# A wait of TensorE moved from ahead of a tile's last transposes into the middle of its h matmuls, in a spectral convolution on one core

## Chip, core and metric

The kernel runs on one core of a Trainium2 chip. Its time is the device time in microseconds of one execution. Everything is float32.

## What is computed

The reference is one layer of a Fourier neural operator on x of shape (16, 256, 256, 64) (batch, height, width, channels): a truncated 2-D Fourier transform, a mixing of channels for each kept mode, the inverse transform, and a linear map of the channels with a residual.

```python
fft = jnp.fft.rfftn(points, axes=(1, 2))
idx1 = jnp.concatenate([jnp.arange(H - M1 // 2, H), jnp.arange(0, M1 // 2)])   # 20 rows of modes
modes = fft[:, idx1, :M2, :]                                                   # 20 columns of modes
modes = jnp.einsum('xyij,bxyj->bxyi', kernel, modes)
spec = spec.at[:, idx1, :M2, :].set(modes)
ifft = jnp.fft.irfftn(spec, s=(H, W), axes=(1, 2))
return ifft + points @ w_lin.T + points
```

## The kernel before

There are three stages. The first reads all of x once and forms the modes; the second mixes the channels; the third, from about 778 us on, reads all of x a second time and writes the output. The change touches the third stage alone.

**Tiles.** The third stage has 256 tiles: 16 images of 16 tiles each, a tile being 128 rows by 32 columns by 64 channels, 1024 KB. A tile is read into one of four slots of `ring` (L206, queue of SyncE), changed in place by the additions, and written out from the same slot (L262, the same queue). On TensorE one loop iteration (`quarter`) holds four tiles.

**TensorE's work for one tile, in program order** (`quarter`, `turn_x`, `inverse_h`, `inverse_w`, `linear`):

- it waits until the tile has been loaded (`x_in`), then turns three quarters of it into banks 0, 1 and 2: 12 transposes, L478, `turn_x(Q, t, 0..2)`
- it waits for `added`, `now_in` and `copies_in`, then turns the last quarter into bank 3: 4 transposes
- `inverse_h`: 8 matmuls of 512 columns (L500, 16 records of the trace, two for each matmul), two for each g from 0 to 3. They start the sums in banks 4 + g: g = 0 and 1 are the banks of the tile's first half, g = 2 and 3 those of its second half
- it waits for ScalarE's copies of the four turned quarters into `xt` (L606), executes a nop, and runs `inverse_w` for a later tile into banks 0 and 1 (L486, 32 records)
- `linear(0)` into banks 4 and 5 and `linear(1)` into banks 6 and 7: 64 matmuls, 128 records, L514

**VectorE's work for one tile.** A copy out of banks 0 and 1 (L691), then four additions (L697, `add_x`): banks 4 and 5 when `linear(0)` is done, banks 6 and 7 when `linear(1)` is done. Each raises `added` by one. A memset ahead of the third stage raises it by a credit, 1 in this kernel, so that a wait for `4 * n + 1` asks for all four additions of n tiles.

**The queue of SyncE** (`inverse`) does for each tile j: wait until `added` says that its four additions are done, issue its store, wait until the store of tile j - 1 has landed, and issue the load of tile j + 3 into the slot that this frees:

```python
sp.wait_ge(added, b * UNITS + 4 * (j + 1) + 1)
sp.dma_start(x_tile(out, b, j), slot(...)).then_inc(stored[j % SLOTS_3], 16)
...
sp.wait_ge(stored[before], 16 * n)
load_again(b if j2 < TILES else b + 1, j2 % TILES)
```

GpSimd prepares the operands of `inverse_w` (L312) and of `inverse_h` (L321).

Of the kernel before, what the change touches and what calls it, by code (L numbers as in the profile page):

```python
# [43 lines left out]
UNITS = TILES * TILE // UNIT  # L44
# [23 lines left out]
def spectral_conv(nc, x, k_re, k_im, w_lin, t_h, t_w, t_id, t_iw, t_ih, out):  # L68
    NB = x.shape[0]
    BH = NB // 2  # L70
    with ExitStack() as ctx:  # L71
        def sb(name, shape, dt):
            return ctx.enter_context(nc.sbuf_tensor(name, shape, dt))

        def sem(name):
            return ctx.enter_context(nc.semaphore(name))
# [41 lines left out]
        credit = sb("credit", [P, 4], F32)  # L118
# [35 lines left out]
        added = sem("added")  # L154
        stored = [sem(f"stored{s}") for s in range(SLOTS_3)]

        def slot(s):
            return ring[:, s * TILE:(s + 1) * TILE]

        def x_tile(t, b, j):  # L160

            hh, wq = j % 2, j // 2
            return t[bass.ds(b, 1), hh * P:(hh + 1) * P, wq * TILE_W:(wq + 1) * TILE_W, :].rearrange(
                "b h w c -> h (b w c)")
# [34 lines left out]
        @block.sync  # L199
        def _(sp):  # L200
            def load(b, j):
                sp.dma_start(slot(j % SLOTS), x_tile(x, b, j)).then_inc(x_in[j % SLOTS], 16)

            def load_again(b, j):
                s = SLOTS - SLOTS_3 + j % SLOTS_3
                sp.dma_start(slot(s), x_tile(x, b, j)).then_inc(x_in[s], 16)  # L206

            sp.dma_start(dft_h[:], t_h).then_inc(dft_h_in, 16)
            for j in range(SLOTS):
                load(0, j)  # L210
            for dst, src in ((ident, t_id), (dft_w, t_w)):
                sp.dma_start(dst[:], src).then_inc(tables_in, 16)
            sp.wait_ge(w_zeroed, 1)
            for e in range(2):
                sp.dma_start(w_nat[e * C:(e + 1) * C, e * C:(e + 1) * C], w_lin).then_inc(tables_in, 16)
            for dst, src in ((inv_w, t_iw), (inv_h, t_ih)):
                sp.dma_start(dst[:], src).then_inc(inv_in, 16)


            def forward(b, last):  # L220
                for t in range(TILES // 2):
                    later = t + SLOTS // 2
                    if last and later >= TILES // 2:
                        break
                    sp.wait_ge(h_done, b * (TILES // 2) + t + 1)
                    for hh in range(2):
                        if later < TILES // 2:
                            load(b, 2 * later + hh)
                        else:
                            load(b + 1, 2 * (later - TILES // 2) + hh)  # L230

            with sp.Fori(0, NB - 1) as b:
                forward(b, False)
            forward(NB - 1, True)


            def kernels(q, row):
                for t, src in enumerate((k_re, k_im)):
                    flat = src[bass.ds(row, 1)].rearrange("x y i j -> (x y i) j").rearrange("(s p) j -> p s j", p=P)
                    dst = kbuf[q].rearrange("p (s t j) -> p s t j", t=2, j=C)[:, :, t, :]  # L240
                    sp.dma_start(dst, flat).then_inc(k_in[q], 16)

            assert 2 * 2 * KN <= 2 * TILE
            sp.wait_ge(h_done, NB * (TILES // 2) - 3)
            kernels(0, 10)
            kernels(1, 0)
            with sp.Fori(1, 10) as k:
                minus_k = sp.snap(k * -1 + 10)
                sp.wait_ge(kt_group, 6 * k - 3)
                kernels(0, 10 + k)  # L250
                sp.wait_ge(kt_group, 6 * k)
                kernels(1, minus_k)

            for j in range(SLOTS_3):
                load_again(0, j)

            def inverse(b, first, last):
                for j in range(TILES):  # L260
                    sp.wait_ge(added, b * UNITS + 4 * (j + 1) + 1)
                    sp.dma_start(x_tile(out, b, j), slot(SLOTS - SLOTS_3 + j % SLOTS_3)).then_inc(  # L262
                        stored[j % SLOTS_3], 16)
                    if (first and j == 0) or (last and j + SLOTS_3 - 1 >= TILES):
                        continue
                    before = (j - 1) % SLOTS_3
                    n = TILES // SLOTS_3 * b + (j - 1) // SLOTS_3 + 1
                    sp.wait_ge(stored[before], 16 * n)
                    j2 = j + SLOTS_3 - 1
                    load_again(b if j2 < TILES else b + 1, j2 % TILES)  # L270

            inverse(0, True, False)
            with sp.Fori(1, NB - 1) as b:
                inverse(b, False, False)
            inverse(NB - 1, False, True)
            for s in range(SLOTS_3):
                sp.wait_ge(stored[s], 16 * TILES // SLOTS_3 * NB)
# [69 lines left out]
        def _(pe):  # L347
# [126 lines left out]
            def turn_x(Q, t, half):  # L474

                for q in range(4):
                    at = (SLOTS - SLOTS_3 + t) * TILE + (4 * half + q) * P
                    last = pe.transpose(bank[half][:, P * q:P * (q + 1)], ring[:, at:at + P], ident[:])  # L478
                last.then_inc(xt_done, 1)

            def inverse_w(v, first_bank):

                for cc in range(2):
                    for g in range(4):
                        for r in range(2):
                            last = pe.matmul(bank[first_bank + r][CLASS * g:CLASS * g + ROWS,  # L486
                                                                  cc * WCLASS:(cc + 1) * WCLASS],
                                             copies[HALF * r:HALF * r + MODES, v % 2, CLASS * cc:CLASS * cc + ROWS],
                                             inv_w[HALF * r:HALF * r + MODES, g * WCLASS:(g + 1) * WCLASS],
                                             start=True, stop=True, skip_group_check=True,  # L490
                                             tile_position=(HALF * r, CLASS * g))
                last.then_inc(iw_done, 1)

            def inverse_h(t):

                hh, par = t % 2, t // 2
                for g in range(4):
                    rows = slice(CLASS * g, CLASS * g + ROWS)
                    for half in range(2):
                        last = pe.matmul(bank[4 + g][half * C:(half + 1) * C, :],  # L500
                                         inv_h[rows, hh, half * C:(half + 1) * C], rows_now[rows, par, :],
                                         start=True, stop=False, skip_group_check=True,
                                         tile_position=(CLASS * g, half * C))
                last.then_inc(now_used, 1)
# [14 lines left out]
            def quarter(Q):  # L519

                for t in range(4):
                    pe.wait_ge(x_in[SLOTS - SLOTS_3 + t], 16 * (Q + 2 * NB + 1))
                    pe.wait_ge(b_in, 4 * Q + t + GROUPS)
                    for half in range(3):
                        turn_x(Q, t, half)
                    pe.wait_ge(added, 4 * (4 * Q + t) + 1)
                    pe.wait_ge(now_in, 2 * Q + t // 2 + 1)
                    pe.wait_ge(copies_in, 2 * (4 * Q + t + GROUPS + 1))
                    turn_x(Q, t, 3)
                    inverse_h(t)  # L530
                    pe.wait_ge(xt_in, 4 * (4 * Q + t) + 4)
                    pe.nop(nofuse=True)
                    inverse_w(t, 0)
                    linear(0)
                    linear(1)
# [5 lines left out]
            with pe.Fori(0, QUARTERS * NB) as Q:  # L541
                quarter(Q)
# [72 lines left out]
        def _(dve):  # L615
# [57 lines left out]
                    kernels(2 * k + 2, 0)  # L673
                take_spread(k)

            dve.memset(credit[:, 2:3], 0.0).then_inc(added, 1)
            combine(0)
            kernels(2, 0)
            step(1)
# [78 lines left out]
```

## Time and profile before

| what | value |
|---|---|
| median of 3 runs | 2293.05 us (2292.6 to 2303.97) |
| the profiled execution, its own time | 2296.01 us |
| its span, first to last instruction | 2294.2 us |
| TensorE matmul busy | 1984.4 us, 86% |
| TensorE weight load busy | 1385.0 us, 60% |
| VectorE busy | 847.3 us, 37% |
| ScalarE busy | 778.2 us, 34% |
| GpSimd busy | 222.3 us, 10% |
| moved by DMA | 819.56 MB, mean 357 GB/s |

The profiled execution took 1.8 us more than its span; that lies around the program. Busy shares are averages over the three stages. PE stands for TensorE's matmuls, PEld for its weight loads, DVE for VectorE, ACT for ScalarE, POOL for GpSimd and SPq for SyncE's queue, which issues the transfers.

### The profile page before, as it was taken

The numbers are of one execution on the slowest core, as the hardware profiler recorded it, in microseconds if no ns is written. First come the engines' busy times: TensorE is split into PE (matmuls) and PEld (weight loads), VectorE is DVE, ScalarE is ACT, GpSimd is POOL, SyncE is SP. The second block draws the span as 40 slices with busy tenths as digits, with TensorE's granted clock in tenths as the row PEclk, the third lists the DMA queues.
The fourth block names the chain that finished last, engine by engine and source line by source line (L and its number), as shares of the span: only waits on it lengthen the run. The fifth ranks groups of instructions, "written<-read, shape, count | busy, mean of one in ns | idle before, by whom it ended". The sixth has DMA issues, their size and how long they took to land. (4 is left out here: it accounts for less than half of the span.)

```text
span 2294.2 us, 126070 instructions
## 1 busy us (share of the span) xinstructions
PE 1984.4 (86%) x56797; PEld 1385.0 (60%) x56797; DVE 847.3 (37%) x1454; ACT 778.2 (34%) x1311; POOL 222.3 (10%) x669
## 2 busy tenths in 40 slices
PE   5767676767789799999999999999999999999998
PEld 1333243333368577777777777777777777777776
DVE  0001010101023344544544454455445444544454
ACT  2323232323323133333333333333333333333333
POOL 0000000000011211111111111111111111111100
PEclk8989898998989799999999999999999999999999
DMA  9999999999967399999999999999999999999998
GB/s 399 421 422 422 422 422 422 422 422 422 422 174 186 114 344 356 356 354 359 355 355 355 358 356 354 358 355 353 356 360 354 355 356 358 355 354 357 357 355 314
DMA packets 163313, 819.56 MB, mean 357 GB/s; under 512 B 64493, under 2 KB 64853, under 8 KB 64981
## 3 DMA queue, kind: packets, MB, share of 16 engines
q1 hardware_dynamic: 163285, 819.16, 95.4%
q8 instruction: 21, 0.34, 0.1%
q14 instruction: 7, 0.06, 0.0%
HBM read 550.67 MB, written 268.44 MB: 357 GB/s over the span
## 5 line engine op out<-in xcount | busy, mean ns | idle before, releaser
L606 ACT COPY xt<-banks 128x512 f32<-128x512 f32 x1024 | 550.7, 592 | 982.2 <-PE banks L478 972.8
L697 DVE TENSOR_TENSOR ring<-banks,ring 128x512 f32<-128x512 f32 x1024 | 636.3, 684 | 87.0 <-PE banks L514 79.4
L478 PE MATMUL banks<-ident,ring 128*128 128x128 f32 x4096 | 561.1, 280 | 82.3 <-DVE ring L697 73.0
L514 PE MATMUL banks<-w_two,xt 64*64 64x64 f32 x32768 | 537.5, 220 | 6.4 <-issue 6.4
L478 PEld LDWEIGHTS banks<-ident,ring 128*128 128x128 f32 x4096 | 441.1, 141 | 163.1 <-issue 144.2
L514 PEld LDWEIGHTS banks<-w_two,xt 64*64 64x64 f32 x32768 | 502.0, 135 | 32.5 <-issue 6.8
L375 PE MATMUL banks<-ring,dft_h 128*32 128x512 f32 x2048 | 291.4, 704 | 185.7 <-DMA ring<-in_x 152.3
L691 DVE COPY held<-banks 117x256 f32 (+1 forms) x272 | 115.5, 424 | 697.7 <-PE banks L486 697.7
L375 PEld LDWEIGHTS banks<-ring,dft_h 128*32 128x32 f32 x2048 | 64.1, 120 | 382.1 <-issue 293.9
L500 PE MATMUL banks<-rows_now,inv_h 21*64 21x512 f32 x4096 | 286.1, 615 | 0.0
L556 ACT COPY spec<-banks 128x512 f32<-128x512 f32 x128 | 132.8, 1038 | 346.4 <-PE banks L375 346.4
L312 POOL COPY copies<-spec 40x42 f32 (+1 forms) x512 | 128.3, 251 | 1055.5 <-PE banks L486 1000.1
L171 DVE COPY spec<-banks 128x336 f32<-128x336 f32 x64 | 47.6, 744 | 442.7 <-PE banks L391 437.8
L486 PEld LDWEIGHTS banks<-inv_w,copies 40*21 40x21 f32 x8704 | 77.6, 98 | 216.5 <-issue 210.4
L486 PE MATMUL banks<-inv_w,copies 40*21 40x64 f32 x8704 | 125.3, 225 | 3.8 <-POOL copies L312 2.2
L321 POOL COPY rows_now<-held 117x512 f32<-117x512 f32 x128 | 78.0, 609 | 258.7 <-DVE held L691 179.0
L410 PEld LDWEIGHTS banks<-dft_w,spec 128*64 128x64 f32 x2688 | 93.9, 137 | 12.7 <-issue 12.7
L410 PE MATMUL banks<-dft_w,spec 128*64 128x80 f32 x2688 | 96.5, 233 | 0.0
L391 PEld LDWEIGHTS banks<-ident,spec 128*128 128x128 f32 x512 | 62.9, 153 | 40.2 <-ACT spec L556 40.2
L500 PEld LDWEIGHTS banks<-rows_now,inv_h 21*64 21x64 f32 x4096 | 59.8, 130 | 43.3 <-issue 43.3
L391 PE MATMUL banks<-ident,spec 128*128 128x128 f32 x512 | 66.7, 294 | 18.1 <-ACT spec L556 18.1
L192 DVE COPY held<-banks 128x200 f32 (+1 forms) x32 | 13.8, 508 | 152.8 <-PE banks L410 152.8
(35 smaller groups left out, 324.7 us busy)
## 6 DMA issues: line engine op xcount, KB each, us to landing
ring<-in_x SPq DMA_DIRECT2D x512, 1024.0 KB, 8.2
out_y<-ring SPq DMA_DIRECT2D x256, 1024.0 KB, 4.8
ring<-in_k_re SPq DMA_DIRECT2D x20, 320.0 KB, 3.5
ring<-in_k_im SPq DMA_DIRECT2D x20, 320.0 KB, 4.2
dft_w<-in_t_w SPq DMA_DIRECT2D x1, 320.0 KB, 18.5
inv_h<-in_t_ih SPq DMA_DIRECT2D x1, 128.0 KB
inv_w<-in_t_iw SPq DMA_DIRECT2D x1, 104.0 KB
ident<-in_t_id SPq DMA_DIRECT2D x1, 64.0 KB, 18.3
```

What stands on the lines that cost most here:

```text
L312: pool.tensor_copy(dst, src).then_inc(copies_in, 1)
L375: last = pe.matmul(bank[t % 2][32 * g:32 * g + 32, :], dft_h[:, hh, :], tile[:, :, 16 * g:16 * g + 16], start=hh == 0, stop=hh == 1, tile_ ...
L391: last = pe.transpose(bank[2 + j % 4][:, P * q:P * (q + 1)], hrow[:, c16 * W + wh * P:c16 * W + (wh + 1) * P], ident[:])
L410: last = pe.matmul(bank[6 + k // 6][half * C:(half + 1) * C, at:at + 2 * MODES], hcol[:, (wh * ROWS + m) * C:(wh * ROWS + m + 1) * C], dft ...
L478: last = pe.transpose(bank[half][:, P * q:P * (q + 1)], ring[:, at:at + P], ident[:])
L486: last = pe.matmul(bank[first_bank + r][CLASS * g:CLASS * g + ROWS, cc * WCLASS:(cc + 1) * WCLASS], copies[HALF * r:HALF * r + MODES, v % ...
L500: last = pe.matmul(bank[4 + g][half * C:(half + 1) * C, :], inv_h[rows, hh, half * C:(half + 1) * C], rows_now[rows, par, :], start=True, ...
L514: last = pe.matmul(o, xt[rows, 2 * s + q // 4, at:at + C], w_two[rows, :], start=False, stop=q == UW - 1, skip_group_check=True, tile_posi ...
L556: act.copy(sub(hrow, t * TILE_W, [[1, TILE_W], [W, 16]]), bank[t % 2][:].rearrange("p (w c) -> p w c", c=16)).then_inc(h_evac, 1)
L606: act.copy(xt[:, half, :], bank[half][:]).then_inc(xt_in, 1)
L691: dve.tensor_copy(dst, src).then_inc(b_in, 1)
L697: dve.tensor_tensor(x_unit, sub(bank[4 + 2 * s + r][:], 0, [[1, UW], [UW, C]]), x_unit, ALU.add).then_inc(added, 1)
```

## The change

The credit of the memset is raised from 1 to 3, and the wait of SyncE's queue by the same 2, so that this wait asks for what it asked before. TensorE's wait ahead of the last transposes keeps its number, and by that it now asks for the first two of the four additions of the tile before (banks 4 and 5) and no longer for all four. A new wait, with a nop of its own, stands in `inverse_h` between g = 1 and g = 2 and asks for all four.

```diff
-                    sp.wait_ge(added, b * UNITS + 4 * (j + 1) + 1)
+                    sp.wait_ge(added, b * UNITS + 4 * (j + 1) + 3)
...
-            def inverse_h(t):
+            def inverse_h(Q, t):
 
                 hh, par = t % 2, t // 2
                 for g in range(4):
+                    if g == 2:
+                        pe.wait_ge(added, 4 * (4 * Q + t) + 3)
+                        pe.nop(nofuse=True)
                     rows = slice(CLASS * g, CLASS * g + ROWS)
...
-                    inverse_h(t)
+                    inverse_h(Q, t)
...
-            dve.memset(credit[:, 2:3], 0.0).then_inc(added, 1)
+            dve.memset(credit[:, 2:3], 0.0).then_inc(added, 3)
```

## Rows read from the trace of the kernel before

**Rows 1.** The page: span, busy tenths of PE and DMA in 40 equal slices.

```profile
span 2294.2 us, 126070 instructions
PE   5767676767789799999999999999999999999998
DMA  9999999999967399999999999999999999999998
```

**Rows 2.** Windows of stages one and three: us; busy per engine; PEclk, DMA share, GB/s.

```profile
300.00:400.00 100.00, 68.94 (x822) 33.40 (x822) 8.49 (x14) 29.82 (x34) 0.00 (x0) 0.88 1.01 422
1500.00:1600.00 100.00, 94.73 (x3264) 71.00 (x3264) 49.38 (x85) 36.27 (x68) 13.44 (x42) 1.00 0.98 357
```

**Rows 3.** PE's transposes on the page; PE's waits from 1100 to 2200 us.

```profile
L478 PE MATMUL banks<-ident,ring 128*128 128x128 f32 x4096 | 561.1, 280 | 82.3 <-DVE ring L697 73.0
...
PE banks L478 <- DVE ring L697: 53.5, 185, 0.4
```

**Rows 4.** Timeline of stage three: start us, us, engine line op; two tiles.

```profile
1499.83 0.34 SPq L262 DMA_DIRECT2D out_y<-ring  x1
1500.03 0.65 PE L478 MATMUL banks<-ident,ring 128*128 128x128 f32 x4 [0.38 <-DVE ring L697]
1500.54 0.35 SPq L206 DMA_DIRECT2D ring<-in_x  x1
1500.61 1.11 PE L500 MATMUL banks<-rows_now,inv_h 21*64 21x512 f32 x16
1500.72 0.58 ACT L606 COPY xt<-banks 128x512 f32<-128x512 f32 x1 [0.35 <-PE banks L478]
...
1501.09 0.63 PE L500 MATMUL banks<-rows_now,inv_h 21*64 21x512 f32 x8
...
1501.66 0.45 PE L486 MATMUL banks<-inv_w,copies 40*21 40x64 f32 x32
...
1502.03 2.10 PE L514 MATMUL banks<-w_two,xt 64*64 64x64 f32 x128
...
1503.26 2.48 DVE L697 TENSOR_TENSOR ring<-banks,ring 128x512 f32<-128x512 f32 x4 [0.38 <-PE banks L514]
...
1504.06 1.53 PE L478 MATMUL banks<-ident,ring 128*128 128x128 f32 x12
1504.75 1.57 ACT L606 COPY xt<-banks 128x512 f32<-128x512 f32 x3 [3.44 <-PE banks L478]
...
1505.88 0.65 PE L478 MATMUL banks<-ident,ring 128*128 128x128 f32 x4 [0.29 <-DVE ring L697]
...
1510.11 1.52 PE L478 MATMUL banks<-ident,ring 128*128 128x128 f32 x12
```

**Rows 5.** Timeline, SyncE's queue: the 5th and the 253rd of the 256 stores.

```profile
810.10 0.33 SPq L262 DMA_DIRECT2D out_y<-ring  x1
...
2272.23 0.33 SPq L262 DMA_DIRECT2D out_y<-ring  x1
```

**Rows 6.** Line L206 (loads), then L262 (stores), 1500 to 1530 us.

```profile
DMA to landing us min/median/max: 6.4/6.8/6.8
...
DMA to landing us min/median/max: 4.6/4.8/4.8
```

**Rows 7.** Two stores five tiles apart, and line L262 at each one's issue.

```profile
939.80 0.34 SPq L262 DMA_DIRECT2D out_y<-ring  x1
...
DMA to landing us min/median/max: 5.3/5.3/5.3
...
969.22 0.34 SPq L262 DMA_DIRECT2D out_y<-ring  x1
...
DMA to landing us min/median/max: 4.8/4.8/4.8
```

**Rows 8.** DMA view, GB/s in slices of 0.15 us: 1500 to 1506, then 2284 to 2290.

```profile
GB/s 601 218 655 218 328 546 273 601 218 655 164 710 164 710 109 710 109 109 492 273 109 55 437 273 109 55 546 328 492 382 492 382 492 382 382 492 382 437 437 437
...
GB/s 0 0 0 0 0 382 492 382 492 328 546 273 601 109 765 0 819 55 601 273 601 218 55 0 0 0 0 0 0 0 0 0 0 0 0 0 0 0 0 0
```

## Prediction

> **What bounds the kernel now.** I read the page first. Its slices show that the stage up to 700 us and the long last stage differ: PE is at 9 tenths only in the last one, DMA is at 9 in both [rows 1]. The change touches the last stage, so the question is which of the two sets its pace. The windows put numbers to it: from 300 to 400 us the DMA share is 1.01 at 422 GB/s, loads only; from 1500 to 1600 us it is 0.98 at 357 GB/s, with PE at 94.73 of 100 us [rows 2]. Both are near full. The waits decide: in the last stage PE waits for nothing but VectorE's additions, 53.5 us in 185 waits from 1100 to 2200 us, 0.29 us each, and 73.0 us in the whole run; it never waits for a loaded tile [rows 3].
>
> The timeline shows the loop that sets the pace [rows 4]. PE starts the last transposes at 1500.03, the h matmuls at 1500.61, `inverse_w` at 1501.66, the linear matmuls at 1502.03. VectorE adds from 1503.26 to 1505.74. PE has meanwhile turned three quarters of the next tile, from 1504.06 on, and starts its last transposes at 1505.88, 0.14 us after the last addition. One lap, 5.85 us, goes through PE and VectorE, and no transfer is in it. Over the stage, the 5th and the 253rd store are 1462.13 us apart [rows 5]: 5.896 us for each of 248 tiles.
>
> **The change, part by part.**
>
> The wait that goes. The last transposes now need only the first two of the four additions before them. At 0.62 us each, these end near 1504.5, and the transposes of the first three quarters end near 1505.59 (1504.06 + 1.53), so nothing is waited for there. PE's own lap without a wait is 4.03 us (1500.03 to 1504.06) plus about 1.5 us for 12 transposes: 5.55 us, with 5.5 and 5.6 as bounds [rows 4].
>
> The wait that comes. Between g = 1 and g = 2 it asks for all four additions. The h matmuls start in two bursts of eight, at 1500.61 and 1501.09 [rows 4]. With transposes from 1505.55 on, the second burst is due at 1505.55 + 0.58 + 0.48 = 1506.61. The additions end at 1505.74: cover of 0.87 us, so the wait costs nothing. If the cover were gone, each 0.1 us would cost 25 us over 248 laps. What is queued behind it on PE is the second burst, `inverse_w` and the linear matmuls. The trace has no nop at this place. From below it costs nothing, since the bursts are 0.48 us apart anyway; from above I take 0.20 us, the step from the start of the fourth transpose (1500.03 + 0.65 - 0.27 = 1500.41) to the first h matmul, where PE changes from one kind of work to another. I take zero, since PE turns out below to have about 0.2 us to spare in each lap.
>
> The rest. ScalarE's last copy must be done before `inverse_w`. Its three earlier copies end at 1506.32, the fourth takes 0.58, so 1506.90, against 1507.18 for the end of the h matmuls: cover 0.28 us [rows 4]. The wait of SyncE's queue and the credit rise by the same two and cost nothing; the store still follows the fourth addition. No transfer is added.
>
> What is late next. If PE's lap were all, the stage would gain (5.896 - 5.55) x 248 = 86 us, or the 73.0 us of waits that the page counts. But each lap moves one load and one store, 2.097 MB, and at 5.55 us that is 378 GB/s; this stage shows 357 [rows 2]. So the transfers have to be priced.
>
> A steady load takes 6.8 us from issue to landing and a store 4.8 [rows 6]. The load issued at 1500.54 lands near 1507.3, and its transposes start at 1510.11 [rows 4]: 2.8 us of slack in each lap. At the present pace that slack stays, so the transfers can do a lap in less than 5.896 us. How much less shows where something held them up: at 939.80 a store took 5.3 us, and the one five tiles later, at 969.22, again 4.8 [rows 7]. In this stretch the issues are 29.42 us apart, 5.884 a tile, while the landings are 974.02 - 945.10 = 28.92 apart: 5.78 us a tile with a backlog behind them (5.76 to 5.80 by the rounding). That is the DMA's own lap, and I take it.
>
> Two other readings bound it. From the share: 5.896 x 0.98 / 1.01, if the 1.01 of the load stage is what full means, gives 5.72 us [rows 2]. From the pieces: a load at 422 GB/s takes 2.49 us; a store with no load behind it fills 18 slices of 0.15 us, 2.7 us, at 389 GB/s [rows 8]; and in the running lap nine slices, from 1502.55 to 1503.90, move only 212 GB/s against 421 in the other 31, which loses 1.35 x (1 - 212/421) = 0.67 us. The sum is between 2.49 + 2.49 + 0.67 = 5.65 and 2.49 + 2.70 + 0.67 = 5.86. So the lap of the transfers lies between 5.65 and 5.87 us.
>
> In every case it is longer than PE's 5.55. PE will eat the 2.8 us of slack in about 12 tiles, and from there on wait for loads, some 0.23 us a tile.
>
> The Trainium skill, page "DMA: Bandwidth & Descriptors", section "Specifications", gives 435 GB/s as the ceiling of the fabric and about 358 GB/s as the HBM limit of one core. The first would leave the transfers hidden (a lap of 4.82 us, an estimate from the page), the second would leave nearly nothing to gain (5.86 us). The load stage's 422 GB/s speaks against the second as a general limit, the 357 GB/s of this stage agrees with it [rows 2].
>
> **The sum.** The pace: (5.896 - 5.784) x 248 = 27.8 us less. The slack used up once: 2.8 us less, since the last load's tile no longer lies waiting. Together 30.6 us: 2296.0 - 30.6 = 2265.4 for an execution like the profiled one, which is 1.8 us over its span and 3.0 us over the median of the runs. Against the median: 2262.5, say 2263 us.
>
> **The rivals.**
>
> A. The transfers stay hidden and PE becomes the bound. For it: a store alone moves as fast as loads do, and the slow stretch may come from how loads and stores meet now. Against it: share 0.98, and the slow decay after 939.80. Time: 73 to 86 us less, 2207 to 2220 us. Between A and the forecast the transfers' lap may be 5.6 to 5.68.
>
> B. The transfers are at their ceiling already. If the 357 GB/s are all that this mix yields, the lap is 2.097 / 0.357 = 5.874 us: 5.5 + 2.8 = 8.3 us less, 2285 us. For it: the share of 0.98, at 9 tenths through the whole stage [rows 1, 2]. Against it: the five laps at 5.78. It would come out so, too, if the HBM limit of that page held.
>
> C. Slower: the slow stretch grows. In the new steady state a load is issued as soon as the store before the last has landed, and the load then stands in the queue before the store ahead of it begins; now it is issued 0.71 us behind that store [rows 4]. A store with no load behind it has no slow stretch [rows 8], so the load's presence makes it, and more of it could make more. At half as much again the transfers' lap is 5.784 + 0.34 = 6.12 us, and the kernel loses 0.224 x 248 - 2.8 = 53 us: 2346 us. It decides against the change from 0.12 us more on the lap, which is 0.24 us more of slow stretch. Against it: after 939.80 the backlog was larger and the lap 5.78.
>
> D. The change doesn't do what it says: the wait between the bursts costs as much as the one removed, since the second burst or the nop keeps PE from going on. PE's lap stays near 5.85 us, 2293 us. Against it: 0.87 us of cover.
>
> **How the numbers follow.** Forecast, a lap of 5.68 to 5.85 us, so 2238 to 2279 us: 0.58. A, with all between it and the forecast: 0.12. B: 0.17. C: 0.08. D: 0.05. A measurement of this kernel can tell about 0.5%, 11.5 us, from no change. Forecast and A are faster: 0.70. B and D are within: 0.22. C is slower: 0.08. The range, 2228 to 2288 us, holds the forecast and B and leaves out most of A, then C and D.
>
> **What would show it.** In the profile after: PE's transposes (L478) wait for the load, DMA ring<-in_x, for 50 to 60 us in all, and hardly for VectorE; the new wait in `inverse_h` shows no idle time; PE's busy share of a window rises from 94.7 to about 96.5; the DMA share rises to 0.99 or 1.00 at 363 GB/s; stores take about 7.5 us and loads about 8 from issue to landing, as they queue; VectorE's additions end well ahead of the wait. A would show no wait for loads and 375 GB/s or more. B would show waits for loads of 0.3 us a tile at an unchanged rate. C would show a rate under 357. D would show PE idle inside L500. The forecast is wrong above all if the transfers' lap under a lasting backlog is not the one of the five tiles after 939.80.

## The result and the profile after

The changed kernel takes 2230.1 us (median of 4 runs, 2223.42 to 2233.93) against 2295.82 us for the kernel before in the same comparison: a ratio of 0.9705, 95% interval 0.9669 to 0.9742. The forecast was 2263 us, a ratio of 0.987. The direction was right, the forecast gain was less than half of what came, and the time lies near the low end of the range. In the medians and ratios below, runs more than 1.5% slower than the fastest of the same kernel are left out.

The page after: span and slices, the chain that ended last, the transposes, the h matmuls, and the issues.

```profile
span 2229.7 us, 126582 instructions
...
DMA  9999999999976489999999999999999999999998
GB/s 398 421 422 422 422 422 422 422 422 422 422 263 144 120 310 377 374 373 369 373 368 371 375 367 378 370 366 370 373 373 367 373 373 374 371 372 369 368 378 327
...
DMA 57%; PE 32%; issue 5%; DVE 4%; ACT 1%; SPq 1%; POOL 0%; ACTq 0%; DVEq 0%; POOLq 0%
...
L478 PE MATMUL banks<-ident,ring 128*128 128x128 f32 x4096 | 506.1, 277 | 67.7 <-DMA ring<-in_x 64.7
...
L503 PE MATMUL banks<-rows_now,inv_h 21*64 21x512 f32 x4096 | 285.4, 613 | 0.0
...
ring<-in_x SPq DMA_DIRECT2D x512, 1024.0 KB, 9.5
out_y<-ring SPq DMA_DIRECT2D x256, 1024.0 KB, 6.6
```

The chain that ended last now goes mostly through transfers (57% of the span, with the loads of the first stage in it). PE's transposes, which waited 73.0 us for VectorE [rows 3], wait 64.7 us for loads and for VectorE's additions not at all. Stores take 6.6 us from issue to landing in the median instead of 4.8 [rows 6].

The windows from 1000 to 2000 us, a stretch that lies within the last stage in every kernel here; before, then after. The last two columns are the DMA share and GB/s.

```profile
1000.00:2000.00 1000.00, 945.40 (x32630) 708.72 (x32615) 493.57 (x849) 363.44 (x677) 135.98 (x422) 1.00 0.98 356
```

```profile
1000.00:2000.00 1000.00, 951.00 (x33992) 742.45 (x33984) 514.95 (x885) 363.05 (x708) 142.96 (x443) 1.00 0.97 372
```

Two figures come out of such a row, and most of the study goes by them. A tile moves 2.097 MB, so 2.097 MB by the rate is the lap: 5.89 us before, 5.64 us after. The lap times the share is the time that a DMA engine is occupied in each tile: 5.77 us before, 5.47 us after. (The share is rounded to 0.01, so this figure is good to about 0.03 us.) The same bytes occupied the engines 0.30 us less. A fixed price of the transfers, which the prediction assumed, is not what these rows show.

The timeline after, PE's transposes, the h matmuls and VectorE's additions for two tiles:

```profile
1505.82 2.48 DVE L700 TENSOR_TENSOR ring<-banks,ring 128x512 f32<-128x512 f32 x4
...
1506.61 1.97 PE L478 MATMUL banks<-ident,ring 128*128 128x128 f32 x16
...
1508.51 1.11 PE L503 MATMUL banks<-rows_now,inv_h 21*64 21x512 f32 x16
...
1509.55 0.45 PE L486 MATMUL banks<-inv_w,copies 40*21 40x64 f32 x32
...
1511.16 2.48 DVE L700 TENSOR_TENSOR ring<-banks,ring 128x512 f32<-128x512 f32 x4 [0.38 <-PE banks L517]
...
1513.07 1.97 PE L478 MATMUL banks<-ident,ring 128*128 128x128 f32 x16 [1.04 <-DMA ring<-in_x]
...
1514.96 1.11 PE L503 MATMUL banks<-rows_now,inv_h 21*64 21x512 f32 x16
```

All 16 transposes now run in one piece, and the h matmuls follow 1.90 us after their start, with no idle time in them: the page has 0.0 us ahead of L503, and `inverse_w` starts 1.04 us after the first h matmul, where it was 1.05 us before [rows 4]. In the first of the two tiles, where no load was late, the additions end at 1508.30 and the second burst of the h matmuls is due at 1508.51 + 0.48 = 1508.99 [rows 4]; in the second they end at 1513.64, against 1515.44. The new wait has nothing to wait for. What is left is the idle 1.04 us ahead of the transposes, for a load.

SyncE's queue after:

```profile
1360.88 0.34 SPq L262 DMA_DIRECT2D out_y<-ring  x1
1361.81 0.35 SPq L206 DMA_DIRECT2D ring<-in_x  x1
1366.22 0.34 SPq L262 DMA_DIRECT2D out_y<-ring  x1
1367.60 0.35 SPq L206 DMA_DIRECT2D ring<-in_x  x1
1371.95 0.34 SPq L262 DMA_DIRECT2D out_y<-ring  x1
1373.65 0.35 SPq L206 DMA_DIRECT2D ring<-in_x  x1
```

Before, the load stood 0.52 to 0.72 us behind its store between 1000 and 2000 us, 0.53 in the median; the 0.71 of [rows 4] is one of the longest. In these rows it stands 0.93, 1.38 and 1.70 us behind, because the queue waits for the landing of the store before, and that lands later. Over the same 1000 us it is 0.52 to 2.4 us, 1.07 in the median and 1.23 in the mean. Some laps are quick, 5.34 us between these first two stores, and others are longer since PE waits in them.

### The profile page after: what moved, and what is told of

The parts are those of the page before. It is cut to its first block, busy times and chain, and to the rows that moved or that the text cites. A ratio compares the mean times of both kernels' runs of the same rounds, so it can differ in the third digit from the quotient of the medians.

```text
span 2229.7 us, 126582 instructions
## 1 busy us (share of the span) xinstructions
PE 1929.4 (87%) x56797; PEld 1386.3 (62%) x56797; DVE 847.3 (38%) x1454; ACT 753.4 (34%) x1311; POOL 222.3 (10%) x669
## 4 chain that ended last, share of the span: by engine, by line
DMA 57%; PE 32%; issue 5%; DVE 4%; ACT 1%; SPq 1%; POOL 0%; ACTq 0%; DVEq 0%; POOLq 0%
DMA ring<-in_x 40%; DMA out_y<-ring 17%; PE banks L478 7%; PE banks L375 6%; PE banks L517 5%; DVE ring L700 4%; PE banks L503 4%; PE banks L435 2%; PE banks L410 2%; PE banks L486 2%; PE banks L391 2%; PE banks L360 1%; SPq L202 1%; PE banks L448 0%; ACT spec L559 0%
## 5 line engine op out<-in xcount | busy, mean ns | idle before, releaser
L609 ACT COPY xt<-banks 128x512 f32<-128x512 f32 x1024 | 526.2, 600 | 940.8 <-PE banks L478 940.8
L478 PE MATMUL banks<-ident,ring 128*128 128x128 f32 x4096 | 506.1, 277 | 67.7 <-DMA ring<-in_x 64.7
L478 PEld LDWEIGHTS banks<-ident,ring 128*128 128x128 f32 x4096 | 445.6, 141 | 93.5 <-DMA ring<-in_x 46.6
L503 PE MATMUL banks<-rows_now,inv_h 21*64 21x512 f32 x4096 | 285.4, 613 | 0.0
L503 PEld LDWEIGHTS banks<-rows_now,inv_h 21*64 21x64 f32 x4096 | 59.7, 130 | 43.0 <-issue 43.0
```

The costliest lines, as they stand in the source:

```text
L503: last = pe.matmul(bank[4 + g][half * C:(half + 1) * C, :], inv_h[rows, hh, half * C:(half + 1) * C], rows_now[rows, par, :], start=True, ...
L609: act.copy(xt[:, half, :], bank[half][:]).then_inc(xt_in, 1)
```

## Experiments

Theory D: the transfers need a fixed time for each tile, and this is the lap. Theory S: the four slots make the lap. Theory L: how far a load stands behind its store sets how long the transfers take.

### Eight slots

```diff
-SLOTS_3 = 4
+SLOTS_3 = 8
...
-                s = SLOTS - SLOTS_3 + j % SLOTS_3
+                s = (4 + j) % SLOTS
...
-                for t in range(4):
-                    pe.wait_ge(x_in[SLOTS - SLOTS_3 + t], 16 * (Q + 2 * NB + 1))
+                for t in range(8):
+                    pe.wait_ge(x_in[(4 + t) % SLOTS], 16 * (Q + 2 * NB + 1))
```

> The changed kernel with eight slots for the last stage instead of four: loads run up to seven tiles ahead, and a load no longer waits for a store that is still under way. Theory D (the transfers themselves need 5.65 us a tile, the slots don't matter): about 2230 us as the changed kernel, PE goes on waiting for loads about 0.3 us a tile. Theory S (four slots make the lap: each load has to wait for the landing of a store, and the DMA engines stand empty meanwhile): the lap falls towards PE's own 5.34 us, 248 x 0.31 = 77 us less at most, 2155 to 2190 us, and PE's waits for loads nearly vanish.

Measured: 3214.77 us, 1.398 times the kernel before (1.3954 to 1.4009). Neither theory expected this, and the run tells nothing of the slots. The loops of PE and VectorE had to hold eight tiles in place of four, and the page shows what came of it: DMA packets of kind instruction, and PE's linear matmuls.

```profile
q8 instruction: 461, 7.55, 1.0%
...
L520 PE MATMUL banks<-w_two,xt 64*64 64x64 f32 x32768 | 656.1, 237 | 369.1 <-issue 369.1
```

461 packets of instructions, 7.55 MB, in place of 21 and 0.34 MB in the changed kernel, and PE idle for 369.1 us ahead of the linear matmuls with nothing to wait for that the profile shows. That the code of the longer loop was loaded again and again is the likely reading. The run with less work for PE and eight slots, further down, fits it: its loop of eight tiles is no longer in PE records than the loop of four here (8 x 192 against 4 x 384), and its page has 21 packets again.

### The wait ahead of the first h matmul

```diff
-                    if g == 2:
+                    if g == 0:
```

> The changed kernel with the new wait ahead of the first h matmul instead of between g = 1 and g = 2. If what matters is only that the wait has left the last transposes: same as the changed kernel, about 2230 us, since the additions end some 0.4 us before the first h matmul. If the place in the middle is needed: PE idles ahead of L503 and the time rises, by up to 0.3 us a tile where the load isn't late.

Measured: 2226.76 us, ratio 0.9684 (0.9657 to 0.9710), the same as the change. The place between the halves isn't what brings the gain. What both kernels share is that the wait has left the transposes, and neither profile shows a wait for VectorE's additions there.

### Loads later in the kernel before

```diff
                     sp.wait_ge(stored[before], 16 * n)
+                    sp.nop(nofuse=True)
+                    sp.wait_ge(iw_done, b * TILES + GROUPS + j + 2)
```

> The kernel before, with each load issued about 1.6 us later (it also waits for the inverse_w matmuls of the next tile). PE has 2.8 us of slack for loads here, so the time should stay near 2296 us. Theory L (the slow stretch of a store comes from a load that stands in the queue behind it, and shrinks when the load comes later): stores land in about 4.2 to 4.5 us instead of 4.8. Rival theory B (the slow stretch belongs to the store, whatever stands behind): 4.8 us as before.

Measured: 2295.23 us, ratio 0.9977 (0.9963 to 0.9991). The lap is unchanged, as PE and VectorE set it. The window from 1000 to 2000 us, and line L262 in it:

```profile
1000.00:2000.00 1000.00, 945.59 (x32629) 708.48 (x32628) 493.16 (x848) 363.89 (x677) 136.68 (x422) 1.00 0.93 356
```

```profile
DMA to landing us min/median/max: 4.4/4.5/4.6
```

In its timeline a store is issued at 1500.34 and the load at 1502.88; between 1000 and 2000 us the lag is 2.28 to 2.56 us. At the same rate, 356 GB/s, the share fell from 0.98 to 0.93: 5.48 us occupied a tile in place of 5.77, and stores land in 4.5 us in place of 4.8. Theory L holds in the kernel before, where nothing else was changed: a load issued 2.5 us behind its store makes the pair 0.3 us cheaper for the engines.

### Loads a little later in the kernel before

```diff
                     sp.wait_ge(stored[before], 16 * n)
+                    sp.nop(nofuse=True)
+                    sp.wait_ge(xt_done, b * UNITS + 4 * j + 8)
```

> The kernel before, with each load also waiting for the last transposes of the next tile: issued about 1.0 to 1.3 us behind its store, between the 0.53 us of the kernel before and the 2.4 us of the run with the loads later. The time stays at about 2296 us. Theory L (how far a load stands behind its store sets how much of the store runs slow): the stores' landing and the DMA share lie between those of the two, 4.8 and 4.5 us. If only a lag beyond some point helps, or the lag doesn't matter and something else in that run did it: 4.8 us or 4.5 us flat.

Measured: 2297.6 us (one run). In the timeline the load at 1508.48 stands 0.93 us behind the store at 1507.55; from 1000 to 2000 us the lag is 0.78 to 1.05 us.

```profile
1000.00:2000.00 1000.00, 945.26 (x32576) 707.88 (x32577) 492.72 (x848) 365.10 (x680) 136.66 (x422) 1.00 0.95 356
```

The share is 0.95, 5.60 us a tile, between the two. So three lags at one and the same lap give 5.77, 5.60 and 5.48 us. The stores' landing is 4.5 us already, so of the two signs that were expected to lie between, only the share did.

### Less work for PE

```diff
-                for q in range(2 * UNIT // P):
+                for q in (0, 7):
```

> The changed kernel with a quarter of the linear matmuls (q = 0 and 7 alone; the rest of the linear map is left out of the output): PE's own lap falls from 5.34 to about 3.8 us. Theory D (the transfers' own 5.65 us a tile): the time stays at about 2230 us. Theory S (the chain load, work, store, load through four slots makes the lap): a shorter work part shortens the chain by 1.5 us in four laps, lap about 5.3 us, about 2140 us.

Measured: 2189.07 us (one run). Both theories missed: the time fell, against D, but by less than half of what S expected. The window from 1000 to 2000 us:

```profile
1000.00:2000.00 1000.00, 819.98 (x17549) 575.58 (x17529) 514.39 (x914) 383.92 (x730) 146.00 (x454) 0.93 0.96 382
```

382 GB/s is a lap of 5.49 us, with the engines occupied 5.27 us of it. There is no fixed lap of the transfers; and the engines still stood free for 0.2 us a tile although PE was not the bound (its transposes waited 162.5 us for loads in this window). The 5.27 us speak against theory L as the whole account, too: the loads stand 0.94 us behind their stores here in the median (0.52 to 2.4), hardly otherwise than in the changed kernel, and yet the pair is 0.20 us cheaper. No run explains this.

### Less work for PE, with eight slots

The edits of the first and the last run together. The loop of eight short tiles executes as many PE instructions as that of four long ones.

> A quarter of the linear matmuls as in the run with less PE (2189 us, 5.48 us a tile with four slots), now with eight slots; the loop of eight short tiles holds as many PE instructions as the loop of four long ones, so no code has to be fetched. Theory S (the four slots hold the transfers up): the DMA engines' idle 0.2 us a tile goes and the lap falls below 5.3 us. Theory D (the transfers alone): 5.45 to 5.5 us. Theory L (a load early in the queue behind a store makes the store slow): loads are now issued right behind the store, several tiles ahead, so the slow stretch is back at its length in the kernel before and the lap rises to 5.7 to 5.9 us, 2240 to 2295 us.

Measured: 2237.56 us (one run). Two stretches of it, 833 to 953 and 1529 to 1636 us:

```profile
833.00:953.00 120.00, 104.73 (x2119) 70.64 (x2117) 62.50 (x112) 46.78 (x90) 16.26 (x53) 0.91 0.98 350
1529.00:1636.00 107.00, 84.83 (x1953) 59.62 (x1940) 56.30 (x100) 41.64 (x80) 16.02 (x50) 0.97 1.00 389
```

The engines are hardly ever free, the share is 0.98 to 1.00, but the rate swings between 350 and 389 GB/s, laps of 5.99 and 5.39 us, and the kernel is 48 us slower than with four slots. From 1500 to 1600 us it even moved 410 GB/s. More slots don't help here, against S. The run is no support for L either. The time lies just under L's 2240 us, but L's premise did not come about: the loads were issued 3.9 to 6.5 us behind the last store, about 0.5 us ahead of the next one. Stores took 10.8 us to land and loads 8.8 in the median, so several transfers stood in the queue at once, and the lag of one issue behind another no longer tells what runs beside what. No run explains the swing.

### Half of each store

```diff
-                    sp.dma_start(x_tile(out, b, j), slot(...)).then_inc(
+                    sp.dma_start(x_tile(out, b, j)[:, 0:TILE // 2], slot(...)[:, 0:TILE // 2]).then_inc(
```

> The changed kernel, which stores only the first half of each tile's columns (the rest of the output is left out), so that transfers are a quarter less. Then PE is the bound and shows its own lap: 5.34 us by the first laps of the changed kernel, 248 x (5.65 - 5.34) = 77 us less, about 2155 us. By the prediction's lap of 5.55 us it would be 2206 us.

Measured: 2170.53 us (one run). PE's transposes here, and PE's waits from 1000 to 2000 us:

```profile
1500.86 1.97 PE L478 MATMUL banks<-ident,ring 128*128 128x128 f32 x16
1506.20 1.97 PE L478 MATMUL banks<-ident,ring 128*128 128x128 f32 x16
1511.55 1.97 PE L478 MATMUL banks<-ident,ring 128*128 128x128 f32 x16
1517.09 1.96 PE L478 MATMUL banks<-ident,ring 128*128 128x128 f32 x16
```

```profile
PE banks L478 <- issue: 0.2, 1, 0.2
```

PE waits for no other engine and for no load, and its laps are 5.34, 5.35 and 5.54 us. The time is 15 us above what 5.34 in each lap would give, and the rows show where most of it goes: in the timeline from 1500 to 1560 us one lap in four is 0.2 us longer, and a loop iteration holds four tiles. That makes 5.39 us in the mean. With PE's work left as it is, about 2170 us is what PE itself allows.

### Loads later in the changed kernel

The edit of the run with the loads later, on the changed kernel.

> The changed kernel, with each load also waiting for the inverse_w matmuls of the next tile: issued about 2 us behind the store instead of 1.4. Theory L: fewer slow packets, so a lap of 5.45 to 5.6 us, 2180 to 2220 us, unless the later issue empties the queue. Theory S (the chain of load, work, store through four slots is what counts): the later issue lengthens the chain by 0.6 us in four laps, lap 5.7 to 5.8 us, 2245 to 2270 us.

Measured: 2167.89 us (2164.42 to 2170.73), ratio 0.9433 (0.9416 to 0.9449). It beats the change by a further 2.8% and is as fast as the kernel that stores half. The window from 1000 to 2000 us, PE's waits in it, and a store with its load:

```profile
1000.00:2000.00 1000.00, 991.38 (x35504) 775.70 (x35500) 537.68 (x926) 379.86 (x740) 149.21 (x463) 1.00 1.00 388
```

```profile
PE banks L480 <- DMA ring<-in_x: 2.2, 5, 1.2
```

```profile
1401.09 0.34 SPq L262 DMA_DIRECT2D out_y<-ring  x1
...
1402.88 0.35 SPq L206 DMA_DIRECT2D ring<-in_x  x1
```

388 GB/s, a lap of 5.40 us. Both theories' ranges missed: S had the wrong direction, and L had the right one with less gain than came. PE's waits for loads went from 47.7 us in this window of the changed kernel to 2.2 us. A wait added to the queue that issues the loads made the loads come in time. The engines are occupied 5.40 us a tile against 5.47, so only a small part is cheaper transfers; the larger part, some 0.17 us, is time in which they stood free before. The load stands 1.79 us behind its store in these rows and 1.9 us in the median, nearly always between 1.8 and 2.1, where the changed kernel had 0.5 to 2.4. Whether the longer lag or the even one did it, no run separates. The share is 1.00 now, so PE and the transfers end level: neither has much to spare.

### Loads later still

```diff
                     sp.wait_ge(stored[before], 16 * n)
+                    sp.nop(nofuse=True)
+                    sp.wait_ge(unit_done, b * (UNITS // 2) + 2 * j + 3)
```

> The changed kernel, with each load also waiting for the first half of the next tile's linear matmuls: about 3 us behind its store. Theory P (an even lag keeps the transfers even, and PE is the bound as long as the load still lands in time): at a lap of 5.39 us the load has 3 x 5.39 less about 8 us from the store to its use, so it still lands in time with 1 us or more to spare: 2168 us, as with the lag of 1.9 us. Rival theory M (1.9 us is near the edge; a later load leaves the queue empty ahead of it, and that time is lost): PE waits for loads again, 2190 to 2250 us.

Measured: 2314.3 us in the median of six runs (2296.41 to 2328.74), ratio 1.0065 (1.0025 to 1.0105); four more took 2332 to 2343 us. The change's whole gain is gone. The window from 1000 to 2000 us and PE's waits in it:

```profile
1000.00:2000.00 1000.00, 893.42 (x31710) 693.69 (x31708) 481.21 (x827) 340.78 (x664) 133.24 (x413) 1.00 0.90 347
```

```profile
PE banks L480 <- DMA ring<-in_x: 105.7, 136, 2.0
```

P fell, and M has the direction, though its 2190 to 2250 us were too low. The loads stand 2.8 to 5.0 us behind their stores. The share is 0.90: the engines now have no work for 0.6 us a tile. A chain is the likely reason (a late load makes its tile late, that tile's store late, and the next load with it); it was not tested by itself.

### Loads on ScalarE's queue

```diff
+                    act.wait_ge(stored[u], 16 * Q2)
...
+                    act.dma_start(slot(SLOTS - SLOTS_3 + u), src.rearrange("b h w c -> h (b w c)")).then_inc(
+                        x_in[SLOTS - SLOTS_3 + u], 16)
...
```

The loads and their wait are taken out of SyncE's queue.

> The changed kernel with the loads of the last stage on ScalarE's queue, issued after its four copies of a tile, so that no load stands in the store's queue. Theory L in its strict form (the slow stretch needs a load behind the store in the same queue): slow packets go, lap near PE's 5.34 us, 2155 to 2180 us. Rival theory R (reads and writes that run at the same time share the engines, whatever the queue): lap 5.6 us or more, 2220 us or above.

Measured: 2202.09 us in the median of three runs (2192.75 to 2213.91), ratio 0.9566 (0.9539 to 0.9593); a fourth took 2250.51 us. The window from 1000 to 2000 us:

```profile
1000.00:2000.00 1000.00, 962.45 (x34336) 751.75 (x34328) 520.68 (x895) 367.82 (x716) 145.33 (x448) 1.00 0.97 376
```

The engines are occupied 0.97 x 2.097 / 0.376 = 5.41 us a tile, against 5.47 in the changed kernel and 5.40 with one queue and late loads. The loads stand 1.27 us behind the last store in the median, so the lag is much like the changed kernel's, and the queue is what differs. A queue of their own takes off about 0.06 us: the strict form of L is out, and R held on that point, though the time came below its 2220 us.

### Both the later loads and the wait ahead of the first h matmul

> The changed kernel with the loads 1.9 us behind their stores (2168 us), and the new wait ahead of the first h matmul instead of between the halves. Here PE is the bound, so the place of the wait can show. If the additions are done by then: 2168 us. If the cover is gone at this lap: PE idles ahead of L503's matmuls; each 0.1 us a tile is 25 us.

Measured: 2173.96 us, ratio 0.9453 (0.9433 to 0.9474), against 0.9433 (0.9416 to 0.9449). The intervals overlap, and the page has 0.0 us of idle time ahead of the h matmuls in both. Even where PE sets the pace, the place between the halves shows no gain over one ahead of them that is clear of the noise; if there is one, it is about 0.2%.

## Why the prediction was wrong, step by step

**What bounds the kernel, and that the wait goes.** Right. The transposes' wait for VectorE's additions fell from 73.0 us to nothing, and with it the loop through PE and VectorE as the pace; the cover held.

**The new wait costs nothing.** Right: no idle time ahead of or inside the h matmuls, and both places of the wait measured the same. Rival D is out.

**PE's own lap, 5.55 us.** Too long. It is 5.34 us in most laps where PE waits for nothing, and 5.39 in the mean. The step took 1.5 us for 12 transposes from the length of the merged row [rows 4]; by the starts of the rows all 16 take 1.90 us, and the last four took 0.58 of that before. It didn't touch the sum, but it priced rival A at 2207 to 2220 us where two kernels measured 2168 and 2171.

**The transfers become the bound, PE eats the slack and then waits for loads.** Right in kind: the transposes wait for loads, 64.7 us on the page, a little over the 50 to 60 that were expected. But the engines were expected to be full by then, at a share of 0.99 or 1.00 and 363 GB/s. They show 0.97 and 372: they move more and still stand free for 0.17 us a tile.

**The transfers' lap, 5.784 us.** This is the step that failed: it took the DMA's own lap under a backlog for a fixed price. Put the measured lap into the same sum: (5.896 - 5.64) x 248 + 2.8 = 66 us, so 2296.0 - 66 = 2230 us, and the profiled execution took 2231.54. So the lap is the one term that was off. The five laps after 939.80 [rows 7] did have a backlog, but their loads were issued 0.53 to 0.62 us behind their stores, as close as in every lap of that kernel. In the changed kernel the queue issues them later, and the runs with the loads later in the kernel before show what that alone does: from 5.77 us to 5.60 and 5.48 us occupied a tile, at one and the same lap. That is a part of the fall to the changed kernel's 5.47, and not all of it: 1.07 us of lag in the median (1.23 in the mean) lies near the 0.93 that gave 5.60, and 5.47 is as low as with 2.4 us. What takes off the rest is open. The difference from 5.47 to the lap of 5.64 is engines that stand free; with the later, even loads it was gone.

Nine of the kernels side by side, from 1000 to 2000 us; the lag is that of a load's issue behind the last store's, median and range:

| kernel | lag, us | lap, us | engines occupied a tile, us |
|---|---|---|---|
| before | 0.53 (0.52 to 0.72) | 5.89 | 5.77 |
| before, loads a little later | 0.93 (0.78 to 1.05) | 5.89 | 5.60 |
| before, loads later | 2.44 (2.28 to 2.56) | 5.89 | 5.48 |
| changed | 1.07 (0.52 to 2.4) | 5.64 | 5.47 |
| changed, loads on ScalarE's queue | 1.27 (0.3 to 6.2) | 5.58 | 5.41 |
| changed, loads later | 1.94 (1.8 to 3.2) | 5.40 | 5.40 |
| changed, loads later still | 3.67 (2.8 to 5.0) | 6.04 | 5.44 |
| changed, less work for PE | 0.94 (0.5 to 2.4) | 5.49 | 5.27 |
| changed, less work for PE, eight slots | 4.8 (3.9 to 6.5) | 5.62 | 5.62 |

The first three rows differ in the lag alone, and there a later load is cheaper. The others say that the lag isn't the only thing that counts.

**Rival C had the fact and read it the wrong way.** It said that a load would be issued only when the store before had landed, and took this for a load that stands longer in the queue. The lag behind the store's issue grew, and in the kernel before more lag was cheaper.

**Rival B**, a ceiling at 357 GB/s, is out: 388 GB/s was held for a whole millisecond with the loads later in the changed kernel. By that measurement the HBM limit of about 358 GB/s, weighed in the prediction, does not hold for this core running alone; the Trainium skill says so itself on another page, "HBM Reference", section "Specifications (TRN2)", where that figure is a share for two cores that stream at once, and one alone is put near 425 GB/s.

**The numbers.** The range held 2230.1 us at its very edge; by the prediction's own chances it fell outside the forecast's 2238 to 2279 us, into the 0.12 for rival A and what lies between. Its low side was built from rows of a kernel with one lag, so it bounded the lap at 5.65 from below. That the lap came to 5.64 and the time inside the range is luck: with the loads 1.9 us behind their stores the same work ran at a lap of 5.40 us.

Open is why a load close behind its store makes the engines slower, and what besides the lag moves their price: less work for PE gave 5.27 us at nearly the same lag. No run here separates the issuing of the load from its place among the packets, and with a deep queue (eight slots with less work) the rate swings between 350 and 410 GB/s within one execution.

## What to carry to other kernels

A DMA share near 1 is not a price per byte: multiply it by the lap and see whether that product moves when the order or the spacing of the issues does. Before taking a "saturated" lap out of a trace, check that the transfers in it are issued as they will be after the change. And where a queue alternates stores and loads, the moment of each issue is a parameter worth trying in both directions; here, in the changed kernel, an even 1.9 us behind the store beat the 0.5 to 2.4 us that came by themselves, and waiting further, for the next tile's linear matmuls, lost the whole gain.

## What was not expected of the hardware

- Stores and loads of 1024 KB in turn took 5.77 us of engine time a tile with the load 0.5 to 0.7 us behind the store, 5.60 us at 0.8 to 1.05 us and 5.48 us at 2.3 to 2.6 us, at an unchanged lap of 5.89 us. A quarter of the linear matmuls brought it to 5.27 us at a lag of 0.94 us, unexplained.
- A separate queue for the loads changed that little: 5.41 us, against 5.47 in the changed kernel with one queue.
- Doubling the tiles in the loops of PE and VectorE brought 461 instruction packets in place of 21 and a kernel 40% slower; eight shorter tiles in the same loop had 21 packets again.
- A wait and a nop between the two bursts of h matmuls left no trace in PE's time: 1.04 us from the first h matmul to `inverse_w`, 1.05 without them.
